# Weight pack moved behind six chunks of frames, 128-row frames, later folds and a reordered first batch

### Which function is being tuned?

```python
# x: (32, 256, 23); T_out = 252, context 5, D = 128
xc = concat([x[:, i:i + 252, :] for i in range(5)], axis=-1)          # (32, 252, 115)
h = relu(einsum('btf,of->bto', xc, W) + b)
mean, var = h.mean((0, 1)), square(h - mean).mean((0, 1))             # over all 32 batches
h = (h - mean) * rsqrt(var + 1e-5) * gamma + beta
x = layernorm(h)                                                      # per token
cq, ckv = layernorm(x @ W_dq, q_g, q_b), layernorm(x @ W_dkv, kv_g, kv_b)
q, k, v = cq @ W_uq, ckv @ W_ukv[:, :D], ckv @ W_ukv[:, D:]           # 8 heads of 16, plus 2 rotary each
h = h + causal_attention(q, k, v) @ W_o.T
h = h + top2_of_8_experts(layernorm(h))                               # gelu, 128 -> 256 -> 128
```

### What was edited?

The frames get 128 rows, the added ones zero. The transfer of `pack` moves from the ScalarE queue into the queue of the frames, behind the fourth part, which is after six of sixteen chunks. The parts are of 1, 1, 2, 2, 2, 3, 3, 2 chunks in place of 1, 1, 2, 2, 3, 3, 2, 2, and idle matmuls are spread otherwise among them. The pair of products on the weights moves from behind chunk 5 to behind chunk 12; the row sums on VectorE and the two wide biases on ScalarE move with it. All eight splits of the experts' weights on GpSimd move behind the rotation of batch 0 and the low slots of batch 0. For batch 0, the tokens' high and low parts are made tile by tile; the statistics of tile 0 go by squares on ScalarE and sums on VectorE, those of tile 1 by ScalarE's accumulating squares. Keys come before queries in the slots, each `to_stack` waits only for its own side, and on VectorE the low slots and both moves of the stack come ahead of the next batch's small operations.

```diff
--- before.py
+++ after.py
@@ -18,7 +18,7 @@
 T = T_IN - (CTX - 1)
 TILE = T // 2
 K_IN = CTX * D_IN
-K_PAD = 120
+K_PAD = 128
 D = 128
 N_TOK = B * T
 CH = 2 * T
@@ -37,10 +37,11 @@
 PROJ_W = 3 * D + 4 * ROT
 STAT_W = D + Q_PROJ + KV_PROJ + 1
 
-FRAME_PARTS = (1, 1, 2, 2, 3, 3, 2, 2)
-FILL = {1: 3, 2: 6}
+FRAME_PARTS = (1, 1, 2, 2, 2, 3, 3, 2)
+FILL = {1: 3, 2: 4, 6: 4}
 RING = 3
-FOLD = 5
+FOLD = 12
+PACK_BEHIND = 3
 W_PIECES = 8
 UNITS = N_CH * EXPERTS
 ACTS = 8
@@ -281,10 +282,12 @@
         def _(sp):
 
             at = 0
-            for n, s_part_in in zip(FRAME_PARTS, s_frames):
+            for k, (n, s_part_in) in enumerate(zip(FRAME_PARTS, s_frames)):
                 cols = slice(at * CH, (at + n) * CH)
                 sp.dma_start(frames[:, cols], A["frames"][:, cols]).then_inc(s_part_in, 16)
                 at += n
+                if k == PACK_BEHIND:
+                    sp.dma_start(pack[:, :], A["pack"]).then_inc(s_pack, 16)
             sp.dma_start(pick_raw[:, :, :], A["pick"]).then_inc(s_pick, 16)
             sp.dma_start(token_pack[:, :], A["token_pack"]).then_inc(s_token, 16)
             sp.dma_start(masks[:, :, :], A["masks"]).then_inc(s_masks, 16)
@@ -407,24 +410,16 @@
                 pool.wait_ge(s_var2, c + 1)
                 pool.tensor_tensor(st2[:, 1, :], st2[:, 3, :], half4[:, :], ALU.pow).then_inc(s_pow, 1)
 
-            for k in range(2):
-                split_weights(k)
-
             pool.wait_ge(s_bn, CONV_CH + 2)
             pool.tensor_scalar(group(h, 1), group(relu_own, 1), vecs[:, 8:9], vecs[:, 9:10], ALU.mult, ALU.add)\
                 .then_inc(s_normed1, 1)
             pool.wait_ge(s_normed1, 1)
-            pool.wait_ge(s_hs_hi, 2)
+            pool.wait_ge(s_hs_hi, 3)
             pool.tensor_tensor(group(hs_lo, 1), group(h, 1), group(hs_hi, 1).bitcast(F32), ALU.subtract)\
                 .then_inc(s_hs_lo1, 1)
-            split_weights(2)
             pool.wait_ge(s_token, 16)
             rotate(0)
-            for k in range(3, 6):
-                split_weights(k)
-            rotate(1)
-            for k in range(6, W_PIECES):
-                split_weights(k)
+            pool.wait_ge(s_slot_lo, 2)
             pool.wait_ge(s_ffn_in, 16)
             pool.tensor_copy(gw1_hi[:, :], gw1).then_inc(s_gsplit, 1)
             pool.wait_ge(s_gsplit, 1)
@@ -432,6 +427,11 @@
             pool.memset(be2_two[:, 2 * EXPERTS:], 0.0)
             pool.tensor_copy(be2_two[:, 0:2 * EXPERTS].rearrange("p (a e) -> p a e", a=2),
                              be2.rearrange("p (a e) -> p a e", a=1).to_broadcast([D, 2, EXPERTS])).then_inc(s_be2, 1)
+            for k in range(2):
+                split_weights(k)
+            rotate(1)
+            for k in range(2, W_PIECES):
+                split_weights(k)
             for i in range(1, B):
                 if i >= 2:
                     causal(i - 2, (2,))
@@ -452,7 +452,6 @@
         @block.scalar
         def _(act):
             act.dma_start(conv_in[:, :], A["conv_in"]).then_inc(s_conv_in, 16)
-            act.dma_start(pack[:, :], A["pack"]).then_inc(s_pack, 16)
 
 
             act.wait_ge(s_cell, 2)
@@ -463,7 +462,7 @@
                 if c >= N_CH + RING:
                     act.wait_ge(s_bn, c - RING + 1)
                 act.activation(relu_out(c), bank(c % 4, D, CH), ACT.Relu, bias=conv_bias).then_inc(s_relu, 1)
-                if c == 4:
+                if c == FOLD - 1:
 
                     act.wait_ge(s_pack, 16)
                     act.wait_ge(s_pool_c, 1)
@@ -479,18 +478,19 @@
             act.wait_ge(s_fold, 3)
             act.activation(proj_hi[:, :], bank(5, D, PROJ_W), ACT.Identity).then_inc(s_fold_hi, 1)
             act.wait_ge(s_bn, CONV_CH + 2)
-            for g in range(len(GROUPS)):
-                act.activation(group(hs_hi, g), group(relu_own, g), ACT.Identity, scale=vecs[:, 8:9],
+            for cols in (slice(0, TILE), slice(TILE, T), slice(T, N_TOK)):
+                act.activation(hs_hi[:, cols], relu_own[:, cols], ACT.Identity, scale=vecs[:, 8:9],
                                bias=vecs[:, 9:10]).then_inc(s_hs_hi, 1)
-            def square(g):
-                act.wait_ge(s_stat, g + 1)
-                tiles = stat_tiles(g)
-                act.activation(squares[:, tiles, :], ps[0:TILE, tiles, 0:STAT_W], ACT.Square).then_inc(s_square, 1)
-
-            def square_sums(b):
-
-                act.wait_ge(s_stat, b + 1 if b < 2 else 3)
-                for j in (2 * b, 2 * b + 1):
+
+            def square():
+
+                act.wait_ge(s_stat, 1)
+                act.activation(squares[:, 0, :], ps[0:TILE, 0, 0:STAT_W], ACT.Square).then_inc(s_square, 1)
+
+            def square_sums(b, halves=(0, 1)):
+
+                act.wait_ge(s_stat, b + 2 if b < 2 else 4)
+                for j in (2 * b + t for t in halves):
                     for k, (at, n) in enumerate(((0, D), (D, Q_PROJ), (D + Q_PROJ, KV_PROJ))):
                         act.activation(squares[:, j, at:at + n], ps[0:TILE, j, at:at + n], ACT.Square,
                                        accum_out=sums[:, k, j:j + 1]).then_inc(s_square, 1)
@@ -511,7 +511,7 @@
                 act.activation(sl[:, :, :, :, 0:DQ].rearrange("p t s h d -> p (t s h) d"),
                                x[:, :, :, :, :].rearrange("p t s h d -> p (t s h) d"), ACT.Identity)\
                     .then_inc(s_slot_hi, 1)
-                for side in range(2):
+                for side in (1, 0):
                     at = DQ * (1 + side)
                     act.activation(sl[:, :, side, :, at:at + DQ], x[:, :, side, :, :], ACT.Identity)\
                         .then_inc(s_slot_hi, 1)
@@ -576,7 +576,8 @@
                 act.wait_ge(s_ct, c + 1)
                 act.activation(comb_t[c][:, :], bank(G[c], D, CH), ACT.Identity).then_inc(s_ct_out, 1)
 
-            square(0)
+            square()
+            square_sums(0, (1,))
             token_root(0)
             square_sums(1)
             slots_high(0)
@@ -712,13 +713,13 @@
             for x in stack_mem:
                 V.tensor_copy(x[:, 8 * T:], cell[:, 0:1].to_broadcast([128, WIDE - T])).then_inc(s_blank, 1)
 
-            dve.wait_ge(s_pack, 16)
-            V.tensor_reduce(vecs[:, 11:12], wdq, AX.X, ALU.add).then_inc(s_rowsum, 1)
-            V.tensor_reduce(vecs[:, 13:14], wdkv[:, 0:KV_PROJ], AX.X, ALU.add).then_inc(s_rowsum, 1)
-
             for c in range(CONV_CH):
                 dve.wait_ge(s_relu, c + 1)
                 V.bn_stats(bn[:, c, :], relu_out(c)).then_inc(s_bn, 1)
+                if c == 3:
+                    dve.wait_ge(s_pack, 16)
+                    V.tensor_reduce(vecs[:, 11:12], wdq, AX.X, ALU.add).then_inc(s_rowsum, 1)
+                    V.tensor_reduce(vecs[:, 13:14], wdkv[:, 0:KV_PROJ], AX.X, ALU.add).then_inc(s_rowsum, 1)
                 if c == FOLD + 1:
                     dve.wait_ge(s_fold, 1)
                     V.tensor_copy(yq_t[:, :], bank(6, Q_PROJ, D)).then_inc(s_fold_lo, 1)
@@ -747,17 +748,16 @@
             V.scalar_tensor_tensor(vecs[:, 9:10], vecs[:, 8:9], neg, beta, op0=ALU.mult, op1=ALU.add).then_inc(s_bn, 1)
             dve.wait_ge(s_bn, CONV_CH + 2)
 
-            def token_sums(g):
-
-                dve.wait_ge(s_square, g + 1)
-                tiles = stat_tiles(g)
+            def token_sums():
+
+                dve.wait_ge(s_square, 1)
                 for k, (at, n) in enumerate(((0, D), (D, Q_PROJ), (D + Q_PROJ, KV_PROJ))):
-                    V.tensor_reduce(sums[:, k, tiles], squares[:, tiles, at:at + n], AX.X, ALU.add).then_inc(s_prep, 1)
+                    V.tensor_reduce(sums[:, k, 0:1], squares[:, 0, at:at + n], AX.X, ALU.add).then_inc(s_prep, 1)
                 count[s_prep] += 3
 
             def token_var(g):
                 dve.wait_ge(s_prep, count[s_prep])
-                dve.wait_ge(s_square, (1, 7, 19)[g])
+                dve.wait_ge(s_square, (4, 10, 22)[g])
                 tiles = stat_tiles(g)
                 v, w, x = varis[:, :, tiles], rwork[:, :, tiles], sums[:, :, tiles]
                 link(V.tensor_scalar(v[:, 0, :], x[:, 0, :], 1.0 / D, EPS, ALU.mult, ALU.add))
@@ -947,24 +947,25 @@
             V.tensor_scalar(group(h, 0), group(relu_own, 0), vecs[:, 8:9], vecs[:, 9:10], ALU.mult, ALU.add)\
                 .then_inc(s_normed, 1)
             dve.wait_ge(s_normed, 1)
-            dve.wait_ge(s_hs_hi, 1)
-            V.tensor_tensor(group(hs_lo, 0), group(h, 0), group(hs_hi, 0).bitcast(F32), ALU.subtract)\
-                .then_inc(s_hs_lo, 1)
+            for j in range(2):
+                cols = slice(j * TILE, (j + 1) * TILE)
+                dve.wait_ge(s_hs_hi, j + 1)
+                V.tensor_tensor(hs_lo[:, cols], h[:, cols], hs_hi[:, cols].bitcast(F32), ALU.subtract).then_inc(s_hs_lo, 1)
             dve.wait_ge(s_fold_hi, 2)
             dve.wait_ge(s_fold, 4)
             V.tensor_tensor(proj_lo[:, :], bank(5, D, PROJ_W), proj_hi[:, :].bitcast(F32), ALU.subtract)\
```

(34 more changed lines are left out.)

### Where does the old version spend its time?

The page is one execution under the profiler, slowest core; times in us unless marked ns, Lnnn a source line. Parts: engine busy times, 40 slices in busy tenths (PEclk is TensorE's granted clock), DMA queues, the critical chain, the costliest instruction groups (busy, mean ns, idle before and its releaser), DMA issues.

```text
span 154.2 us, 2391 instructions; the slowest of 8 cores (152.0 to 154.2 us)
## 1 busy us (share of the span) xinstructions
PE 140.9 (91%) x809; PEld 93.4 (61%) x809; DVE 104.4 (68%) x246; ACT 88.1 (57%) x181; POOL 45.8 (30%) x100
## 2 busy tenths in 40 slices
PE   6779899999599899899899689999999999999991
PEld 2233345558284675668566458787567886888650
DVE  4044578848977979779565443837689996979931
ACT  3115578334765357648518765987379956795020
POOL 7227000781919113233304560085730000000000
PEclk9999999879999999999999999999999999999999
DMA  4999999200000000000000000000000000010001
GB/s 109 214 256 247 248 243 359 109 0 6 4 0 0 0 2 4 0 6 0 2 0 0 6 0 0 6 0 0 0 2 0 0 0 4 0 67 0 0 0 67
DMA packets 2619, 7.57 MB, mean 49 GB/s; under 512 B 452, under 2 KB 1488, under 8 KB 2352
## 3 DMA queue, kind: packets, MB, share of 16 engines
q1 hardware_dynamic: 2320, 6.86, 16.4%
q10 hardware_dynamic: 288, 0.57, 1.3%
HBM read 6.88 MB, written 0.52 MB: 48 GB/s over the span
## 4 chain that ended last, share of the span: by engine, by line
PE 72%; DVE 10%; DMA 9%; issue 3%; ACT 2%; SPq 1%; POOL 1%; DVEq 0%
PE ps L1079 9%; DMA frames<-in_frames_dram 9%; PE ps L1081 9%; PE ps L1080 9%; PE ps L1355 8%; PE ps L1104 6%; PE ps L1116 6%; PE ps L1160 3%; DVE neg_max L832 3%; PE ps L1329 2%; PE ps L1244 2%; PE ps L1193 2%; PE ps L1268 1%; PE ps L1196 1%; PE ps L1277 1%
## 5 line engine op out<-in xcount | busy, mean ns | idle before, releaser
L1019 DVE TENSOR_TENSOR act_f<-act_f,ps 128x1008 f32<-128x1008 f32 x16 | 18.7, 1199 | 4.9 <-PE ps L1329 4.9
L646 ACT ACTIVATE act_f<-ps,ffn_pack 128x504 f32<-128x504 f32 x32 | 20.2, 683 | 2.3 <-PE ps L1081 2.2
L1104 PE MATMUL ps<-idle 128*128 128x512 bf16 x63 | 18.8, 443 | 2.2 <-DVE idle L705 1.3
L1116 PE MATMUL ps<-frames,conv_in 120*128 120x504 f32 x32 | 15.6, 620 | 2.7 <-DMA frames<-in_frames_dram 2.7
L832 DVE TENSOR_REDUCE neg_max<-ps 126x2 f32<-126x504 f32 (+1 forms) x24 | 15.2, 676 | 3.2 <-PE ps L1196 2.5
L540 ACT ACTIVATE p<-ps 126x504 f32<-126x504 f32 x24 | 12.8, 586 | 3.2 <-PE ps L1217 2.3
L721 DVE BATCH_NORM_STATS2 bn<-relu_other 128x6 f32<-128x504 f32 x14 | 9.6, 683 | 5.9 <-ACT relu_other L465 5.9
L1079 PE MATMUL ps<-xh,w_hi 128*128 128x504 f32 x32 | 13.5, 420 | 0.0
L654 ACT ACTIVATE weighed_hi<-act_f 128x1008 fp32r<-128x1008 f32 x9 | 9.4, 1046 | 6.7 <-DVE act_f L1019 6.7
L465 ACT ACTIVATE relu_other<-ps,conv_in 128x504 f32<-128x504 f32 x14 | 9.5, 681 | 6.5 <-PE ps L1116 6.5
L1104 PEld LDWEIGHTS ps<-idle 128*128 128x128 bf16 x63 | 6.4, 110 | 11.0 <-issue 4.8
(11 more groups left out here) (231 smaller groups left out, 299.7 us busy)
## 6 DMA issues: line engine op xcount, KB each, us to landing
frames<-in_frames_dram SPq DMA_DIRECT2D x4, 472.5 KB, 14.2
frames<-in_frames_dram SPq DMA_DIRECT2D x2, 708.8 KB, 15.1
w_raw<-in_we_dram SPq DMA_DIRECT2D x1, 1024.0 KB, 19.0
w<-in_we_dram SPq DMA_DIRECT2D x1, 1024.0 KB, 20.8
pack<-in_pack_dram ACTq DMA_DIRECT2D x1, 493.0 KB, 8.5
frames<-in_frames_dram SPq DMA_DIRECT2D x2, 236.2 KB, 5.1
out_dram<-total SPq DMA_DIRECT2D x1, 252.0 KB, 2.1
out_dram<-total SPq DMA_DIRECT2D x2, 126.0 KB, 1.8
```

The lines of the kernel that those rows point to most:

```text
L646: act.activation(act_f[p][:, half, :], bank(UP + 2 * (n % 2) + half, D, CH), ACT.Gelu, bias=be1[:, 2 * e + half:2 * e + half + 1]).then_in ...
L1019: V.tensor_tensor(act_f[p][:, :, :], act_f[p][:, :, :], share, ALU.mult).then_inc(s_weighed, 1)
L1104: mm(bank(k, 128, 512), idle[:, 0:128], idle[:, :], start=True, stop=True)
L1116: mm(bank(c % 4, D, CH), conv_w, chunk(frames, c), start=True, stop=True).then_inc(s_conv, 1)
```

### How fast was the old version?

| | us |
|---|---|
| Time, median of 3 runs | 156.27 |
| Time of the profiled execution | 155.92 |
| Its span, slowest core (spans of all cores 152.0 to 154.2) | 154.2 |
| TensorE busy | 140.9 (91%) |
| VectorE busy | 104.4 (68%) |
| ScalarE busy | 88.1 (57%) |
| GpSimd busy | 45.8 (30%) |

### What happened to the run time?

The kernel now needs 1.6% less time.

The changed kernel takes 153.81 us against 156.29 us, a ratio of 0.9841 (95% interval 0.9819 to 0.9863): 2.5 us faster. The profiled executions, 153.74 and 155.92 us, differ by 2.2 us, and so do their longest spans, 152.0 and 154.2. The forecast was 0.9 us.

A forecast was written before the change was run, and what follows sets the result against it. Bound by frame transfers, then TensorE, up to 25.6 us, then by TensorE alone through fold and idle matmuls to batch 0. Terms +1.1 - 0.45 - 0.96 - 0.5 = -0.8 us gave 155.4 us, range 153.6 to 157.0.

The forecast's parts named there:

- The last frames arrive at about the same time: Frame transfers before the convolution: their order moves, not their sum, so the last frames land at about the same time.
- its only rival: Frame loads: 7% more bytes at an unchanged rate land 1.1 us later, time 156.6 us; no separate chance given.
- The three-chunk part and the pair cost 1.1 us: Convolution's end: five chunks and the weight products remain, 5.3 us from about 21.5, ending near 26.7 instead of 25.6.
- The idle matmuls set the start of the statistics: Behind the convolution: TensorE alone, through the fold and nine idle matmuls of 3.65 us, sets the start of batch 0.
- the moved splits bring nothing here: Ahead of batch 0's statistics: shortening VectorE's chain by moving splits gains nothing while the nine idle matmuls stand.
- Squares and sums of one tile beside the other give 0.45 us: Batch 0's statistics: two tiles' 0.64 + 0.85 us become about 1.05 with one tile beside the other, gaining 0.45.
- The 0.96 us ahead of `to_stack` goes: Low slots no longer stand behind small VectorE operations; `to_stack` starts when its idle matmuls end, saving 0.96 us.
- Another half microsecond up to the scores: Between the stack's moves and the scores: VectorE work no longer stands there, gaining roughly 0.5 us.
- the splits would end in time for the experts: Moved splits on GpSimd: they should still end early enough for the experts; no size given.

### Why was the prediction right on the sign and wrong on the size?

The main cause of the faster time is the transfer rate of the frames. With 128 rows instead of 120 a core loads at 301 to 318 GB/s instead of 236 to 264 (12 to 20 us), while its DMA engines are busy all the time in both. The kernel before with nothing changed but the 128 rows ran at 0.9817 of its time, as much as the whole change (0.9841), and the whole change with 120 rows ran at 0.997. The reordering behind the convolution is a second gain, 0.9892 alone, and the changed parts, idle matmuls and pair give back about 0.6 to 0.85 us.

- **"The last frames arrive at about the same time": wrong, and this step failed.** The forecast took the rate as given, as 120 rows had it, and its only rival was that eight more rows cost time at that rate. The small transfer issued right behind the frames (the expert pick) landed at 5.80 + 18.0 = 23.8 us before and at 6.66 + 15.0 = 21.7 after (its issue time in the timeline, plus its time to landing in the list of transfers), although the frames carry 7% more bytes. I expected the convolution to end 1.1 us later; it ended 0.92 earlier, a swing of 2.0 us, which is more than the whole miss of 1.6.
- **"The three-chunk part and the pair cost 1.1 us": right at the old rate.** The forecast was an end at 26.7 us; with everything changed but the rows it was 26.94 on the slowest core, and from the landing of the last part but one, at 21.70, it was the 5.2 us that were added up. At the new rate this step no longer describes what happens, since TensorE hardly waits for that part any more. A cost remains all the same: with 128 rows the new parts, idle matmuls, pack and pair end the convolution at 24.72 us on the slowest core and at 24.3 in the median of the cores, the old ones at 23.86 and 23.6. Moving only the pack back did not change that (24.29). The trace of that run points at four idle matmuls of 0.86 us that the change puts ahead of chunk 6; no run takes them out alone.
- **"The idle matmuls set the start of the statistics": right on the cores that count.** On the slowest core they took 3.65 us before and 3.59 after, and the time from the convolution's end to the squares changed by 0.12 us only. On cores at the full clock the forecast that the moved splits bring nothing here does not hold (last section).
- **"Squares and sums of one tile beside the other give 0.45 us": right.** From the start of the squares to the variances 1.55 us became 1.18, a gain of 0.37.
- **"The 0.96 us ahead of `to_stack` goes": right.** 2.86 us between the start of the eight idle matmuls and `to_stack` became 1.90.
- **"Another half microsecond up to the scores": mis-sized.** 0.37 us came up to the first scores, and 0.60 was lost behind them by 55 us, because GpSimd's splits of the experts' weights moved to where VectorE's small operations stand: 0.65 us of work took 1.34. I checked only that the splits would end in time for the experts, not what they would slow. This gain is -0.2 us instead of 0.5.

With the measured gains: 0.92 + 0.12 + 0.37 + 0.95 + 0.37 - 0.60 = 2.1 us, of the 2.2 between the two spans. The rest of the 2.5 is in the 0.4 us by which the profiled execution before lies under its median.

How 128 rows come to be faster is shown in part. That 15 engines carry 120 rows and 16 carry 128 is borne out by the packets: with 120 rows each of the eight transfers has one closing packet less. The Trainium skill, "DMA: Bandwidth & Descriptors", section "Why a DMA increments its semaphore by 16 and not by 1", has the rule: the number of engines is the largest up to 16 that divides the row count, which makes 15 of 120 and 16 of 112 and of 128. The packets agree with all three. But the count is not enough. 16 engines for 15 would be 7%, and the rate rose by about a quarter; and the change with 112 rows (three input features left out), with 16 engines, still loaded at 218 to 258 GB/s. The single packet also takes longer: one of 6048 bytes took 231 ns in the median with 128 rows, 355 to 425 ns with 120 and 372 to 435 ns with 112. The Trainium skill, "DMA: Bandwidth & Descriptors", section "The descriptor swizzle", says that with 128 rows each engine writes to one port of SBUF, in groups of four rows. Were 120 and 112 rows dealt out in runs of eight and seven neighbouring rows, engines would meet at the ports. That would fit the longer packets, but it is argued, and no run here shows which engine writes which rows or isolates the cause.

### What carries over to other kernels?

When a load of fewer than 128 rows is on the critical path, try padding it to 128, even with zeros: here 128 rows in place of 120, 7% more bytes, landed two microseconds sooner, and a count that 16 divides (112) kept the slow rate. Before shifting transfers among queues and positions, compare the GB/s of that stretch with what other transfers of the same trace reach at the same DMA share: before the change the frames came at 243 to 256 GB/s, and the next slice, in which the experts' weights follow them, has 359. When background work is moved off one chain, look at what the engine that shares with it does in the place where the work lands.

### What did the runs show that was not expected?

**The clock decides which core is last.** In the changed kernel, after the short products of the fold, the granted clock fell for a while on three cores and stayed full on five. The slowest core (3), and then core 1, from 28 to 32 us (the third number from the end is the clock):

```profile
28.00:32.00 4.00, 4.00 (x14) 1.84 (x15) 2.69 (x8) 1.78 (x3) 2.79 (x2) 0.59 0.00 0
...
28.00:32.00 4.00, 3.62 (x20) 1.96 (x21) 2.95 (x10) 2.82 (x10) 2.96 (x2) 1.00 0.03 7
```

From the end of the convolution to the first matmul of `to_stack` it is 13.1 us on the five cores and 14.75 on the three, in every kernel with the reordering, to within 0.06 us (in each, two to four cores are of the slower kind). Before, it was 15.5 and 16.6. The gain is larger at the full clock (2.4 us) than at the lower one (1.85). At the lower clock the nine idle matmuls, which the change keeps, take 3.6 us instead of 1.96, and everything behind them comes later. At the full clock the variances of batch 0 began early enough to meet a split on GpSimd, here on core 0 of the kernel before:

```profile
32.73 0.74 POOL L368 TENSOR_TENSOR w_lo<-w_raw,w_hi 128x256 fp32r<-128x256 f32 x1
...
32.96 0.53 DVE L763 TENSOR_SCALAR varis<-sums 126x2 f32<-126x2 f32 x1
```

VectorE's first operation there took 0.53 to 0.56 us on the three cores at the full clock and 0.18 us on the five others, and 0.18 us on every core after the splits had moved: about 0.36 of the 0.55 us by which the two gains differ.

As the time is that of the slowest core of eight, it nearly always contains such a stretch, and some executions contain more (mean clocks near 0.977, and in the one trace of that kind a second stretch between 6 and 14 us): this makes two kernels with equal medians over their cores (150.35 and 150.4) differ by a microsecond in the time (153.8 and 154.9). Whether the pack's place in the frames' queue makes the second stretch rarer is open: the slowest cores of the full change had mean clocks of 0.985 to 0.987 in three executions, and those of the variant with the pack in its own queue were at 0.975 to 0.978 in four of six. That variant ran at another time and perhaps on another chip.
